# Sixteen successive source rows per partition in the adjacency transfers of a graph attention kernel

### What is the reference?

```python
h = relu(layernorm(x))
h_prime = (h @ weight.T).reshape(n, 4, 32)
alpha_src = sum(h_prime * att_src, -1); alpha_dst = sum(h_prime * att_dst, -1)
C = alpha_src[None] + alpha_dst[:, None]
tau = adj.T[..., None] * exp(maximum(0.2 * C, C))
att = tau / sum(tau, axis=1, keepdims=True)
out = x + einsum('mnh,nhf->mhf', adj.T[..., None] * att, h_prime).reshape(n, 128) + bias
```

### Which lines change?

A chunk's rows go to partitions in another order. Before, source row t * 128 + p of a chunk went to partition p, place t. Now row p * 16 + t does. The code of partitions 16g to 16g + 15 at place t is written to column g * 16 + t of the chunk's 128 columns (before t * 8 + g). The bits of a code stand for rows 16 apart, and the source number is computed to match, from the low four bits of the position. The chunks of 4096 sources are loaded by two transfers of 2048 each.

```diff
-                             .rearrange("(t p) m -> p t m", p=P)).then_inc(ring_in[k], 16)
+                             .rearrange("(p t) m -> p t m", p=P)).then_inc(ring_in[k], 16)
...
-                    sp.dma_start(tile_chunk(k), adj[at_source:at_source + PAIR * CT * P, at_target:at_target + P]
-                                 .rearrange("(t p) m -> p t m", p=P)).then_inc(ring_in[k], 16)
+                    for a in range(PAIR):
+                        sp.dma_start(tile_chunk(k)[:, a * CT:(a + 1) * CT, :],
+                                     adj[at_source + a * CT * P:at_source + (a + 1) * CT * P, at_target:at_target + P]
+                                     .rearrange("(p t) m -> p t m", p=P)).then_inc(ring_in[k], 16)
...
+            def codes_of(u, b, c, t):
+
+                chunk = ps_codes[:, u, b, c * CT * GPT:(c + 1) * CT * GPT]
+                return chunk.rearrange("p (g t) -> p g t", t=CT)[:, :, t]
+
...
-                        at_code = (c * CT + t) * GPT
-                        last = pe.matmul(ps_codes[:, u, b, at_code:at_code + GPT], halves[:, t, b, :, 1],
+                        last = pe.matmul(codes_of(u, b, c, t), halves[:, t, b, :, 1],
                                          pack_w[:, :], start=True, stop=True)
...
                     if k == 1:
+                        st.mark(v.tensor_tensor(row_at[:, tiles, :], top_at[:, tiles, :],
+                                                mask_sb[:, 2:3].unsqueeze(2).to_broadcast([P, count, SLOTS]),
+                                                ALU.bitwise_and))
                         st.mark(v.tensor_scalar(src_base[:, tiles, :], top_at[:, tiles, :], float(PACK),
-                                                float(1 - BIAS_EXP), ALU.mult, ALU.add))
-                        st.wait(dve, st.n - 1)
+                                                float(1 - (BIAS_EXP << ROW_SHIFT)), ALU.mult, ALU.add))
+                        st.wait(dve, st.n - 2)
...
+                    if k == 1:
+                        st.wait(dve, st.n - 1)
+                        st.mark(v.scalar_tensor_tensor(src_base[:, tiles, :], row_at[:, tiles, :], float(1 - PACK),
+                                                       src_base[:, tiles, :], ALU.mult, ALU.add))
...
-    masks[:, 0], masks[:, 1] = 0xFF800000, MANTISSA
+    masks[:, 0], masks[:, 1], masks[:, 2] = 0xFF800000, MANTISSA - ROW_SHIFT, (1 << ROW_SHIFT) - 1
```

More of the change, by code:

```diff
@@ L38 @@
 BIAS_EXP = 127
+ROW_SHIFT = 4
 MANTISSA = 23
@@ L111, in gat_kernel @@
         edge_no = edge_no_sb[:, :]
-        mask_sb = sb("mask_sb", [P, 2], U32)
+        mask_sb = sb("mask_sb", [P, 3], U32)
         pack_w = sb("pack_w", [P, GPT], BF16)
@@ L119, in gat_kernel @@
         src_base = sb("src_base", [P, PAIR, SLOTS])
+        row_at = sb("row_at", [P, PAIR, SLOTS], U32)
         bit = sb("bit", [P, BITS, PAIR, SLOTS])
@@ L338, in _ @@
                     sp.wait_ge(ring_used[k], last_i)
-                    sp.wait_ge(ring_in[k - IN_FLIGHT], 16 * last_i + 16)
+                    sp.wait_ge(ring_in[k - IN_FLIGHT], 16 * (last_i + 1 + (k - IN_FLIGHT) // CHUNKS))
                     at_source, at_target = c * PAIR * CT * P, (T - PAIR + b) * P
-                    sp.dma_start(tile_chunk(k), adj[at_source:at_source + PAIR * CT * P, at_target:at_target + P]
-                                 .rearrange("(t p) m -> p t m", p=P)).then_inc(ring_in[k], 16)
+                    for a in range(PAIR):
+                        sp.dma_start(tile_chunk(k)[:, a * CT:(a + 1) * CT, :],
+                                     adj[at_source + a * CT * P:at_source + (a + 1) * CT * P, at_target:at_target + P]
+                                     .rearrange("(p t) m -> p t m", p=P)).then_inc(ring_in[k], 16)
             sp.wait_ge(S["z_stored"], 16 * (PAIRS + 1))
@@ L449, in pack_tile @@
                 k = CHUNKS + b * HALVES + c
-                pe.wait_ge(ring_in[k], 16 * (PAIRS // 2))
+                pe.wait_ge(ring_in[k], 16 * (PAIRS // 2 + 1))
                 halves = ring[:, k].rearrange("p t m -> p (t m)").bitcast(BF16).rearrange(
@@ L453, in pack_tile @@
                 for t in range(PAIR * CT):
-                    at_code = (c * PAIR * CT + t) * GPT
-                    last = pe.matmul(ps_codes[:, 1, b, at_code:at_code + GPT], halves[:, t, :, 1],
+                    last = pe.matmul(codes_of(1, b, c * PAIR + t // CT, t % CT), halves[:, t, :, 1],
                                      pack_w[:, :], start=True, stop=True)
@@ L726, in _ @@
             dve.wait_ge(S["over_zeroed"], 1)
-            E_STEPS, TILE_STEPS = 25, 17
+            E_STEPS, TILE_STEPS = 27, 19
             def find_codes(i, u, part=None):
@@ L1044 @@
     consts[:, slice(*cols["pack"])] = (p[:, None] // PACK == np.arange(GPT)) * 2.0 ** (p[:, None] % PACK)
-    masks = np.zeros((P, 2), np.uint32)
-    masks[:, 0], masks[:, 1] = 0xFF800000, MANTISSA
+    masks = np.zeros((P, 3), np.uint32)
+    masks[:, 0], masks[:, 1], masks[:, 2] = 0xFF800000, MANTISSA - ROW_SHIFT, (1 << ROW_SHIFT) - 1
     nc = bacc.Bacc("TRN2", target_bir_lowering=False, num_devices=1)
```

### Where does the old version spend its time?

The page is one execution under the profiler, slowest core; times in us unless marked ns, Lnnn a source line. Parts: engine busy times, 40 slices in busy tenths (PEclk is TensorE's granted clock), DMA queues, the critical chain, the costliest instruction groups (busy, mean ns, idle before and its releaser), DMA issues.

```text
span 975.5 us, 17813 instructions
## 1 busy us (share of the span) xinstructions
PE 503.8 (52%) x5897; PEld 474.4 (49%) x5897; DVE 654.8 (67%) x2282; ACT 85.5 (9%) x150; POOL 471.7 (48%) x420
## 2 busy tenths in 40 slices
PE   0553445564555555556555455555655555544543
PEld 0453334454555545556555355555555544534443
DVE  5543877766766677666567677767676667776573
ACT  1131010000000000000000000000000000000000
POOL 0363074645555444444555544444555544544563
PEclk9997557767755565575667665557566676567676
DMA  8999999999999999999999999999999999999821
GB/s 242 335 290 248 331 340 339 336 344 333 339 343 341 345 341 327 331 340 344 321 329 345 342 342 344 339 337 341 334 337 338 345 344 341 335 331 234 209 50 34
DMA packets 298392, 303.87 MB, mean 311 GB/s; under 512 B 10472, under 2 KB 290056, under 8 KB 298369
## 3 DMA queue, kind: packets, MB, share of 16 engines
q1 hardware_dynamic: 276080, 273.31, 91.3%
q0 software_dynamic: 13568, 26.08, 8.5%
q10 hardware_dynamic: 8720, 4.20, 1.5%
HBM read 299.25 MB, written 8.52 MB: 315 GB/s over the span
## 4 chain that ended last, share of the span: by engine, by line
DMA 89%; issue 3%; SPq 3%; POOL 3%; DVE 2%; PE 0%; POOLq 0%; ACT 0%; DVEq 0%
DMA ring<-in_adj 87%; POOL gathered L384 3%; DMA gathered<-node_table,src_idx 1%; SPq L296 1%; SPq L319 1%; SPq L298 0%; PE ps_edge L488 0%; SPq L306 0%; DVE top_at L759 0%; DVE top_at L748 0%; DVE codes_left L750 0%; DVE top_code L744 0%; POOLq L96 0%; DVE top_code L755 0%; PE ps_codes L442 0%
## 5 line engine op out<-in xcount | busy, mean ns | idle before, releaser
L384 POOL DMA_INDIRECT gathered<-node_table,src_idx x384 | 438.5, 1142 | 430.4 <-DVE src_idx L878 293.6
L488 PE MATMUL ps_sum<-gathered,edge_rows 128*128 128x132 f32 x744 | 161.7, 410 | 128.0 <-DVE gathered L904 128.0
L488 PEld LDWEIGHTS ps_sum<-gathered,edge_rows 128*128 128x128 f32 x744 | 155.0, 316 | 130.8 <-DVE gathered L904 130.8
L473 PE MATMUL ps_edge<-lists,of_target 128*128 128x149 f32 x768 | 175.9, 404 | 40.1 <-ACT edge_rows L599 33.9
L473 PEld LDWEIGHTS ps_edge<-lists,of_target 128*128 128x128 f32 x768 | 158.2, 280 | 49.5 <-issue 43.1
L442 PE MATMUL ps_codes<-pack_w,ring 128*128 128x8 bf16 x3968 | 121.7, 167 | 97.1 <-DMA ring<-in_adj 97.0
L442 PEld LDWEIGHTS ps_codes<-pack_w,ring 128*128 128x128 bf16 x3968 | 117.8, 101 | 107.2 <-DMA ring<-in_adj 105.0
L744 DVE MAX8 top_code<-ps_codes 128x8 f32<-128x512 f32 x64 | 41.6, 690 | 163.6 <-PE ps_codes L442 162.5
L599 ACT COPY edge_rows<-ps_edge 128x894 f32<-128x894 f32 x64 | 57.9, 904 | 547.6 <-PE ps_edge L473 547.6
L464 PE MATMUL ps_misc<-degree,const_sb 128*128 128x2 f32 (+1 forms) x66 | 19.0, 358 | 126.0 <-DVE degree L820 126.0
L464 PEld LDWEIGHTS ps_misc<-degree,const_sb 128*128 128x128 f32 x66 | 16.3, 306 | 129.0 <-DVE degree L820 122.6
(11 more groups left out here) (115 smaller groups left out, 446.0 us busy)
## 6 DMA issues: line engine op xcount, KB each, us to landing
ring<-in_adj SPq DMA_DIRECT2D x128, 2048.0 KB, 13.4
gathered<-node_table,src_idx POOLq DMA_INDIRECT x384, 2.6
out<-z_out ACTq DMA_DIRECT2D x31, 128.0 KB, 7.4
node_table<-gathered POOLq DMA_DIRECT2D x12, 264.0 KB, 9.4
node_table<-codes_left POOLq DMA_DIRECT2D x2, 264.0 KB, 9.5
node_table<-edge_rows POOLq DMA_DIRECT2D x2, 264.0 KB, 9.1
lists<-in_eye SPq DMA_DIRECT2D x4, 64.0 KB, 3.4
edge_no_sb<-in_edges SPq DMA_DIRECT2D x1, 192.0 KB, 4.4
```

The lines of the kernel that those rows point to most:

```text
L384: pool.indirect_dma_start(gathered[:, u, b, 0:ROW], None, table[:, :], bass.IndirectOffsetOnAxis(src_idx[:, u, b:b + 1], 0), bounds_check= ...
L473: last = pe.matmul(ps_edge[:, e // 3, (e % 3) * LW:(e % 3 + 1) * LW], of_target[:, b, e * P:(e + 1) * P], lists[:, u, b, :], start=True, s ...
L488: last = pe.matmul(sums[:, b * VAL:(b + 1) * VAL], edge_rows[:, u, block, C_HOT:LW], gathered[:, u, block, HEADS:], start=(e == 0), stop=( ...
```

### How long did it take before?

| what | value |
|---|---|
| time, median of 3 runs | 974.65 us (967.68 to 977.09) |
| span of the profiled execution | 975.5 us |
| VectorE busy | 654.8 us (67%) |
| TensorE matmul busy | 503.8 us (52%) |
| GpSimd busy | 471.7 us (48%) |
| ScalarE busy | 85.5 us (9%) |
| moved by DMA | 303.87 MB |

### What was expected?

The adjacency transfers were taken to bound the kernel. The sum was 974.7 us, plus 0 to 1 for added operations, minus 0 to 40 for the row order, likeliest little: 972 us, range 935 to 990.

### Did it help?

The edit saved 3.2% of the run time.

The changed kernel takes 941.9 us (median of 4 runs, 940.33 to 942.6), the kernel before 972.7 us beside it (4 runs, 967.68 to 977.09). The ratio is 0.9676, with a 95% interval from 0.9636 to 0.9715: about 31 us faster. The spans of the two profiled executions, 975.5 and 940.6 us, are 34.9 us apart.

A forecast was written before the change was run, and what follows sets the result against it.

The forecast's parts named there:

- no change: Whole kernel: measured time within 1% of the kernel before, chance 0.49.
- the adjacency transfers bound the kernel: Slices 4 to 35: DMA engines nine tenths busy or more at about 340 GB/s; ring filling is 87% of the chain.
- the order changes neither bytes nor the size of a piece: Adjacency transfers: same 2 MB per chunk in the same 1 KB pieces, only their order differs; neither form joins pieces.
- the order most likely brings little: Adjacency transfers: if a piece's time, 51.6 ns over the run, is the engine's own, nothing moves.
- The term of the sum for the order: Adjacency transfers: minus 0 to 40 us, likeliest little; one nanosecond less per piece is 16 us.
- the split of the last transfers: Last four transfers: the split keeps their 512 B pieces and their bytes; no gain was given.
- one trace couldn't say whether the old order loses in full flow: Adjacency transfers: whether memory answers badly to steps of 4 MB can't be told from a trace with one order.
- The tail: After the last transfer: the added VectorE operations lengthen it by perhaps 1 us.
- The two added VectorE operations: Per pair on VectorE: under 0.3 us, hidden by its idle third except after the last transfer.
- The writes to PSUM at a stride: Codes written at a stride touch TensorE, 57% busy and waiting for the ring; no time was added.
- The way to a slower end: Engines on steps of 4 MB from each other collide in memory; 2 ns more a piece gives 1006 us.

The follow-up runs named there:

- The run with 127 rows: The kernel before with place t of partition p holding row t * 127 + p, not t * 128 + p: 940.43 us, ratio 0.9789.

### Why was the prediction right and wrong?

The forecast was 972 us as the likeliest case, in a range of 935 to 990, with "faster by over 1%" at 0.36 and "no change" at 0.49. Measured were 941.9 us against 972.7. The range held the time, the likeliest case missed it by 30 us, and the class with the largest chance didn't come. That the range held it is in part luck: its 40 us were meant for a piece that takes up to 2.5 ns less throughout the run (1 ns is 16 us), and the gain came in another way.

The runs were made in three series, in which the kernel before took 972.7, 961.5 and 959.7 us; the measured times above are those of the first.

The main cause of the gain: in the old order the sixteen pieces that a partition gets in a transfer lie exactly 4 MB apart in memory, and reads in that pattern lose speed beside the stores of the node table. While they ran, the core moved 273 GB/s before the change and 353 after it. Two runs show it. With the step shortened by one row of 32 KB, and nothing else of the change (a few rows are then read twice and as many not at all, so the output is not the reference's), the kernel took 940.4 us against 961.5 and moved 352 GB/s there. With the old order kept and the table stores left out, that stretch ran at 345 GB/s.

Of the 34.9 us between the two profiled executions about 13 are this stretch, by the rates, and 8 the tail behind the last wait for a chunk. The other 13 lie in full flow, 338 against 344 GB/s, and were seen in the first series alone; that the 4 MB step caused those too is not shown.

- That the adjacency transfers bound the kernel: right. They make up 87% of the chain before and 88% after, and the transfers' gain came out as time.
- That the order changes neither bytes nor the size of a piece, and pays only through the memory: right on the bytes, 273.31 MB by the adjacency's queue before and after. That the gain then lies in the memory fits the run with the shorter step, but no trace looks inside the memory.
- That the order most likely brings little, since a piece's time is the engine's own: wrong as the likeliest case, and this was the step that failed. It was argued from a mean, 51.6 ns for every piece of the run and 339 GB/s in the middle. In the middle it holds: share and rate give 51.9 ns in work per KB in either order. But the page before had a stretch that disagreed, two slices at 290 and 248 GB/s where the engines were nine tenths busy or more, and it went unread. There a KB took 63.6 ns in the old order and 50.1 in the new. The term of the sum for the order, 0 to 40 us and likeliest little, was about 31 us in all, with the split of the last transfers in it.
- That one trace couldn't say whether the old order loses in full flow: true, and the loss changes from series to series. The first pair of traces shows 338 against 344 GB/s, 13 us of the span, with less in work on the engines and no piece slower. In the second series the old order reached 344 with two transfers in flight as with three, and in the third, used for all but the first and last chunks, 343 when the new order stood at 344. The kernel before took 972.7, 961.5 and 959.7 us in the three series, the changed one 941.9 and 941.5; the 11 to 13 us by which the kernel before was faster in the later ones fit the 13 us of full flow.
- The tail, thought to grow by perhaps 1 us: it shrank by 7.8. The split of the last transfers was taken to keep their pieces and bytes, which it does, and given no gain. The last chunks had come at 218 GB/s, and a gather of node rows issued while they still ran landed after 10.46 us. Now they come at 293 GB/s, are through before that gather is issued, and it lands after 2.16. The split alone does this (953.0 us against 961.5, 287 GB/s), and so does the shorter step alone (281 GB/s). With the table stores left out the tail stayed slow: 221 GB/s around that gather, which took 8.98 us. What exactly a long transfer adds to the 4 MB step was not tried further.
- The two added VectorE operations, thought to cost under 0.3 us per pair and to be hidden: right in size, though the mean of 0.3 us per instruction that was given for it makes 0.6 us for two. VectorE was busy for 660.8 us in place of 654.8, or 0.19 us for each of 32 pairs. The tail behind the ring's last wait is 82.4 us with them, and 82.1 and 81.8 us in the kernels with the split alone and with the shorter step, which lack them.
- The writes to PSUM at a stride, thought to be hidden in TensorE's idle time: right. A packing matmul took 171 ns after 167, and all of them together 120.6 us after 121.7.
- The way to a slower end, that engines 4 MB from each other would collide: didn't happen. In the changed kernel partitions that are eight apart have just that spacing, and it is at 344 GB/s in full flow.
- That idle engines waiting for the next transfer were the loss, a theory made after the result: falls for the stretch with the stores. A third transfer in flight left 287 GB/s there, where two had 284, and the time at 0.9992 of the kernel before. For full flow it stays open: the series in which the third transfer was tried had no loss there to begin with.

The Trainium skill, DMA: Bandwidth & Descriptors, Latency and other measured facts, reports that copies between memory tensors whose rows lay 4 MiB apart from partition to partition ran at about half the rate of a 512 KiB pitch, and that 4 KiB more of pitch restored it; it calls aliasing of memory channels an inference. Here the 4 MB lie between the pieces of one partition. The run with 127 rows agrees in kind, 352 GB/s where the exact 4 MB step had 273 to 287, though here the loss was a fifth or so and, in the stretch of the stores, needed a second stream. Where in the memory the two streams meet was seen in no trace here, so that part of the mechanism is argued and not shown.

Open is why the old order lost 13 us in full flow in the first series, about nothing in the second and at most about 2 us in the last. At 51.9 ns per KB in both traces of the first the pieces were not slower, the engines had less in work at a time; why, the traces don't show.

### What carries over to other kernels?

When a transfer walks a matrix whose row size is a power of two, look at the step between a partition's pieces: 128 rows of 32 KB are 4 MB, and a step that isn't such a round number, or sixteen successive rows per partition, kept the full rate here. Read the rate by stretches before calling a transfer bound by its engines: a slice in which the engines are full and the GB/s are a fifth below the others points at the traffic that collides, here stores. A faster stretch pays only until its consumers are behind: without the stores 26 us were hoped for and 9.5 came, since TensorE freed the ring late. A long transfer near the end is worth a trial in halves, since the split of the last four alone brought 8.5 us.

### What did the hardware show that was not expected?

- The loss by the 4 MB step depends on what runs beside it: in the same stretch none without the stores (345 GB/s), a fifth beside them (273 to 287 GB/s against 352 to 356).
- Transfers of 2 MB in 512 B pieces at that step ran in a stretch of 218 GB/s (share 0.89). With the transfers halved it was 287 GB/s, with the step one row shorter 281, and with the halves and the new order together 293.
- A gather issued while the slow ones still ran took 10.46 us to land, and 8.98 in the kernel without table stores. In the kernels where they were through by then it took 2.14 to 2.16.
- A lower rate can be slower pieces or fewer in work: 63.6 against 50.1 ns per KB beside the stores, but 51.9 in both orders in full flow, at 338 and 344 GB/s (estimates from share and rate).
- The same kernel before took 972.7, 961.5 and 959.7 us in three series, a spread of 1.4%, while the changed one took 941.9 and 941.5 us in two of them.
